# Audio tower, second layer: projection pieces, their way through DRAM and the rounding copy rearranged

### Which function is being tuned?

```python
# x (8, 375, 128) -> token layer -> (8, 371, 256); layer 0: attention and one-of-four experts; then layer 1:
xs = layernorm(x); xc = depthwise_conv3(xs); xc = xc + xc @ pe_w.T
q, k, v = (xc @ qkv_w.T) split, each .reshape(b, 16, s, 16), bfloat16    # a head is a run of rows, not of columns
scores = q @ k.T / 4                                       # rounded to bfloat16
o = softmax(scores) @ v; hidden = x + o.reshape(b, s, 256) @ out_w.T
# then: layernorm, gate over 32 experts, top 4, slots of 256 rows an expert, shared expert, weighted sum
```

### What does the change do?

Values are projected in slot 8 instead of 3 and 4, queries and keys in 3, 4 and 5, a tile each. SP writes queries and keys first, reads them back, and then does the same with the values; for sequence 0 the keys are read back by a DMA issued from ScalarE. The three score banks are 0, 1, 2, the spare ones 5 and 6, and one rounding copy takes all three. The third tap of the convolution goes to slot 1 and `pe` to 2, `back_to_rows` and `divide` to 3 and 4, statistics and normalisation of sequence m to 5 and 9, one-hot rows to 13, `cnt` and `place` to 14, `stage` and its copies to 13, 14, 15, 15, and the spreading of the values to 15; outputs and keys stand ahead of the marks in 12. On POOL the inverse deviations of the two sequences change places. Not shown below: the matching lines of `emptied`, `exponential`, `maxima1` and POOL, and the move of `cnt`.

```diff
+s_vw, s_vr = sem("s_vw"), sem("s_vr")
...
-USES = (("tr0", 1), ("tr1", 1), ("pe0", 1), ("pe1", 1), ("o0", -1), ("o1", -1), ("o2", -1), ("v", 1),
-        ("v2", 1), ("qk0", 1), ("qk1", 1), ("qk2", 1), ("t0", -1), ("t1", -1), ("p0", -1), ("p1", -1),
+USES = (("tr0", 1), ("tr1", 1), ("pe0", 1), ("pe1", 1), ("o0", -1), ("o1", -1), ("qk0", 1), ("o2", -1),
+        ("qk1", 1), ("qk2", 1), ("t0", -1), ("t1", -1), ("p0", -1), ("p1", -1), ("v2", 1), ("v", 1),
         ("x0", -1), ("x1", -1), ("g", -1), ("sg0", -1), ("sg1", -1), ("d0", -1), ("d1", -1),
-        ("cnt", -1), ("st0", 1), ("st1", 1), ("st2", 1), ("st3", 1))
+        ("st0", 1), ("st1", 1), ("cnt", -1), ("st2", 1), ("st3", 1))
...
 def spare(n):
-    return ps[:, (2, 6)[n % 2], :]
+    return ps[:, 5 + n % 2, :]
 
 def spare_bf(n, rows, cols):
-    return banks_bf((2, 6)[n % 2], rows, cols)
+    return banks_bf(5 + n % 2, rows, cols)
 
 def here(seq):
...
@@ -1277,6 +1277,18 @@
 xg0f = xg0[:, :, :].rearrange("p t n -> p (t n)")
 xsT = xg0f[:, 0:KC * SP].rearrange("p (k n) -> p k n", k=KC)
 res = xg0f[:, KC * SP:KC * SP + NT * C].rearrange("p (t n) -> p t n", t=NT)
+def write_out(sp, t, lo, hi, done):
+    m = P if t < NT - 1 else LAST
+    sp.dma_start(qkv_flat[lo:hi, t * P * C:(t * P + m) * C].rearrange("s (p c) -> p s c", c=C),
+                 qkvb[0:m, t, lo:hi, :]).then_inc(done, 16)
+
+def read_back(e, s, done):
+    src = qkv_flat[s, 0:S * C].rearrange("(h n) -> h n", h=H)
+    for a, m, w in ((0, HP - 1, NJ * HD), (HP - 1, 1, 2 * HD)):
+        e.dma_start(raw[a:a + m, s, :, 0:w],
+                    src[:, a * NJ * HD:a * NJ * HD + (m - 1) * NJ * HD + w]
+                    .rearrange("h (p n) -> p h n", n=w)).then_inc(done, 16)
+
 def load_rows_of(sp, dst, seq, done):
     sp.dma_start(dst[:, 0:2, :], middle[seq * S:seq * S + 2 * P, :].rearrange("(t p) c -> p t c", p=P)
...
             if here(q):
-                sp.wait_ge(s_v1c, 2 * (q + 1))
                 if q:
-                    sp.wait_ge(s_q1r, 96 * q)
+                    sp.wait_ge(s_q1r, 64 * q)
                 for t in range(NT):
                     sp.wait_ge(s_q1c, NT * q + t + 1)
-                    m = P if t < NT - 1 else LAST
-                    sp.dma_start(qkv_flat[:, t * P * C:(t * P + m) * C]
-                                 .rearrange("s (p c) -> p s c", c=C),
-                                 qkvb[0:m, t, :, :]).then_inc(s_q1w, 16)
+                    write_out(sp, t, 0, 2, s_q1w)
                 sp.wait_ge(s_q1w, 48 * (q + 1))
                 if q:
                     sp.wait_ge(s_sq, q)
                     sp.wait_ge(s_sk, q)
+                read_back(sp, 0, s_q1r)
+                if q:
+                    read_back(sp, 1, s_q1r)
+                    sp.wait_ge(s_vr, 32 * q)
+                sp.wait_ge(s_v1c, 2 * (q + 1))
+                for t in range(NT):
+                    write_out(sp, t, 2, 3, s_vw)
+                sp.wait_ge(s_vw, 48 * (q + 1))
+                if q:
                     sp.wait_ge(s_sv, q)
-                for s in range(3):
-                    for g in range(2):
-                        src = qkv_flat[s, 0:S * C].rearrange("(h n) -> h n", h=H)
-                        a, m = (0, HP - 1) if g == 0 else (HP - 1, 1)
-                        w = NJ * HD if g == 0 else 2 * HD
-                        sp.dma_start(raw[a:a + m, s, :, 0:w],
-                                     src[:, a * NJ * HD:a * NJ * HD + (m - 1) * NJ * HD + w]
-                                     .rearrange("h (p n) -> p h n", n=w)).then_inc(s_q1r, 16)
+                read_back(sp, 2, s_vr)
             if here(step):
                 for k in range(TOPK):
...
+                pe.wait_ge(s_rnd, x)
             for j in range(NJ):
-                if x:
-                    pe.wait_ge(s_rnd, NJ * (x - 1) + j + 1)
-                pe.matmul(ps[0:HP, SCORED[j], 0:HQ], qks[b % 2][r:r + 32, g, 0, j * HP:(j + 1) * HP],
-                          qks[b % 2][r:r + 32, g, 1, :], start=True, stop=True).then_inc(s_u1, 1)
+                mm = pe.matmul(ps[0:HP, j, 0:HQ], qks[b % 2][r:r + 32, g, 0, j * HP:(j + 1) * HP],
+                               qks[b % 2][r:r + 32, g, 1, :], start=True, stop=True)
+            mm.then_inc(s_u1, 1)
 
         def to_keys(x):
...
                     rows_to_columns(xn, q, f"tr{k}", k)
-            if slot == 1 and here(q):
+            if slot == 2 and here(q):
                 pe.wait_ge(s_cv, 3 * KC * (q + 1))
                 for o in range(KC):
                     n = spare_bank(q, f"pe{o}")
@@ -1430,19 +1441,17 @@
                         mm = pe.matmul(spare(n)[:, 0:SP], w_pe[:, k, o * P:(o + 1) * P], cv[:, k, :],
                                        start=(k == 0), stop=(k == KC - 1))
                     mm.then_inc(s_made, 1)
-            if slot == 2 and here(r):
-                for j in range(2):
-                    back_to_rows(r, j)
             if slot == 3 and here(r):
-                back_to_rows(r, 2)
+                back_to_rows(r, 0)
...
             if slot == 3 and here(q):
                 pe.wait_ge(s_xs, KC * (q + 1))
-                project(q, "v", xsT, w_qkv1, (0, 1), 2 * C, 3 * C)
+                project(q, "qk0", xsT, w_qkv1, (0,), 0, 2 * C)
+            if slot == 4 and here(r):
+                back_to_rows(r, 2)
             if slot == 4 and here(q):
-                project(q, "v2", xsT, w_qkv1, (2,), 2 * C, 3 * C)
-                project(q, "qk0", xsT, w_qkv1, (0,), 0, 2 * C)
+                project(q, "qk1", xsT, w_qkv1, (1,), 0, 2 * C)
             if slot == 5 and here(q):
-                project(q, "qk1", xsT, w_qkv1, (1,), 0, 2 * C)
                 project(q, "qk2", xsT, w_qkv1, (2,), 0, 2 * C)
             if slot == 6 and here(r):
                 pe.wait_ge(s_o1, NJ * (r + 1))
@@ -1457,6 +1466,9 @@
                 pe.wait_ge(s_tcD, r + 1)
                 project(r, "p0", xnT, w_out1, (0, 1), 0, C)
                 project(r, "p1", xnT, w_out1, (2,), 0, C)
+            if slot == 8 and here(q):
+                project(q, "v2", xsT, w_qkv1, (2,), 2 * C, 3 * C)
+                project(q, "v", xsT, w_qkv1, (0, 1), 2 * C, 3 * C)
             if slot == 9 and here(r):
                 pe.wait_ge(s_xn3, NT * (r + 1))
...
                 pe.wait_ge(s_took, r + 1)
                 n = spare_bank(r, "cnt")
                 for t in range(NT):
...
@@ -1517,17 +1529,16 @@
         def round1(x):
             if not 0 <= x < HEADS_ALL:
                 return
-            for j in range(NJ):
-                act.wait_ge(s_u1, NJ * x + j + 1)
-                if x >= 2:
-                    act.wait_ge(s_exp1, NJ * (x - 2) + j + 1)
-                act.copy(rounded[:, x % 2, j, :], ps[0:HP, SCORED[j], 0:HQ]).then_inc(s_rnd, 1)
+            act.wait_ge(s_u1, x + 1)
+            if x >= 2:
+                act.wait_ge(s_exp1, NJ * (x - 1))
+            act.copy(rounded[:, x % 2, :, :], ps[0:HP, 0:NJ, 0:HQ]).then_inc(s_rnd, 1)
 
         def exponential(x):
             if not 0 <= x < HEADS_ALL:
                 return
             act.wait_ge(s_max1, x + 1)
-            act.wait_ge(s_rnd, NJ * (x + 1))
+            act.wait_ge(s_rnd, x + 1)
             if x >= 2:
                 act.wait_ge(s_pk, x - 1)
...
                 act.copy(cin[:, 0, 1:S + 1], spare(n)[:, 0:S]).then_inc(s_cinA, 1)
-            if slot == 3 and here(q):
-                n = made(q, "v")
-                if q:
+            if slot in (3, 4, 5) and here(q):
+                n = made(q, f"qk{slot - 3}")
+                if q and slot == 3:
                     act.wait_ge(s_q1w, 48 * q)
-                act.copy(qkvb[:, 0:2, 2, :], spare(n).rearrange("p (t c) -> p t c", t=2)
-                         ).then_inc(s_v1c, 1)
-            if slot == 4 and here(q):
-                n = made(q, "v2")
-                act.copy(qkvb[:, 2, 2, :], spare(n)[:, 0:C]).then_inc(s_v1c, 1)
-            if slot in (4, 5) and here(q):
-                for t in ((0,), (1, 2))[slot - 4]:
-                    n = made(q, f"qk{t}")
-                    act.copy(qkvb[:, t, 0:2, :].rearrange("p s c -> p (s c)"), spare(n)
-                             ).then_inc(s_q1c, 1)
+                act.copy(qkvb[:, slot - 3, 0:2, :].rearrange("p s c -> p (s c)"), spare(n)
+                         ).then_inc(s_q1c, 1)
+            if slot == 5 and q == 0:
...
                 act.copy(xnT[:, 0, 0:HQ].rearrange("c (p j) -> c j p", j=NJ),
                          spare_bf(n, P, HQ).rearrange("c (j p) -> c j p", j=NJ)
                          ).then_inc(s_tcA, 1)
+            if slot == 8 and here(q):
+                n = made(q, "v2")
+                if q:
+                    act.wait_ge(s_vw, 48 * q)
+                act.copy(qkvb[:, 2, 2, :], spare(n)[:, 0:C]).then_inc(s_v1c, 1)
...
             if slot == 12 and here(q):
-                act.wait_ge(s_q1r, 96 * (q + 1))
+                act.wait_ge(s_q1r, 64 * (q + 1))
```

(55 more changed lines are left out.)

24 lines of the change are left out of this document (14 added, 10 removed).

### Where does the old version spend its time?

One profiled execution on the slowest core, in us unless ns is written; L12 is line 12 of the kernel. 1 busy time (PEld: TensorE's weight loads), 2 busy tenths in 40 slices (PEclk: granted clock), 3 DMA queues, 4 the chain that ended last, 5 costly groups with the idle time before them and its releaser, 6 DMA issues. The chain is left out here.

```text
span 1711.7 us, 25299 instructions
## 1 busy us (share of the span) xinstructions
PE 1353.3 (79%) x8844; PEld 961.7 (56%) x8844; DVE 1051.0 (61%) x2389; ACT 804.9 (47%) x1706; POOL 336.5 (20%) x380
## 2 busy tenths in 40 slices
PE   4889999999998826999943998978979888519910
PEld 3657566666665415888831555655656555318810
DVE  4666776776775422333331677887797888507767
ACT  0455555555556502222200778777777788103300
POOL 0000100101000024555320000320321311326610
PEclk8999999999999967999976769889789888659965
DMA  4000011000100104333201122232232240139777
GB/s 164 5 27 32 24 45 32 19 31 24 45 27 19 45 18 141 121 126 118 76 14 36 27 64 72 74 103 67 79 91 48 77 113 12 32 131 291 235 223 229
DMA packets 140873, 135.05 MB, mean 79 GB/s; under 512 B 58945, under 2 KB 124934, under 8 KB 138569
## 3 DMA queue, kind: packets, MB, share of 16 engines
q1 hardware_dynamic: 125244, 88.46, 17.8%
q0 software_dynamic: 14928, 40.40, 7.0%
q10 hardware_dynamic: 576, 4.58, 0.7%
HBM read 78.89 MB, written 62.96 MB: 83 GB/s over the span
## 5 line engine op out<-in xcount | busy, mean ns | idle before, releaser
L1534 ACT ACTIVATE wide<-wide,negm 124x371 bf16<-124x371 bf16 x384 | 208.1, 632 | 3.4 <-DVE negm L1631 3.4
L758 DVE TENSOR_REDUCE negm<-ps 128x3 f32<-128x1113 f32 x128 | 168.1, 1314 | 53.8 <-PE ps L486 53.6
L644 ACT ACTIVATE pT<-ps 128x384 f32<-128x384 f32 x306 | 139.5, 491 | 124.4 <-PE ps L505 123.7
L1524 ACT CAST wide<-ps 124x372 bf16<-124x372 f32 x384 | 156.6, 492 | 53.8 <-PE ps L1369 52.9
L1631 DVE TENSOR_REDUCE negm<-wide 124x3 f32<-124x1113 bf16 x128 | 166.8, 1303 | 7.1 <-ACT wide L1524 7.0
L503 PE MATMUL ps<-wide 99*128 99x384 bf16 x384 | 127.8, 333 | 12.8 <-ACT pT L644 10.5
L1382 PEld LDWEIGHTS ps<-cb,wide 124*124 124x124 bf16 (+1 forms) x1152 | 88.8, 153 | 53.7 <-issue 29.8
L1382 PE MATMUL ps<-cb,wide 124*124 124x124 bf16 (+1 forms) x1152 | 111.1, 245 | 8.1 <-DVE qr L1642 3.8
L379 POOL DMA_INDIRECT slots<-xg,slotu x96 | 96.0, 1000 | 96.3 <-DVE slotu L1729 68.6
L1640 DVE COPY qr<-ps 124x744 bf16<-124x744 bf16 x128 | 68.8, 537 | 73.2 <-PE ps L1382 73.0
L483 PE MATMUL ps<-wide 96*128 96x371 bf16 x384 | 105.7, 325 | 7.0 <-DVE negm L758 4.9
(11 more groups left out here) (309 smaller groups left out, 2835.0 us busy)
## 6 DMA issues: line engine op xcount, KB each, us to landing
wide<-parts SPq DMA_DIRECT2D x23, 640.0 KB, 5.0
wide<-w_expert SPq DMA_DIRECT2D x32, 384.0 KB, 4.0
slots<-cin SPq DMA_DIRECT2D x8, 1060.0 KB, 5.3
big<-slots SPq DMA_DIRECT2D x32, 265.0 KB, 4.2
parts<-zero SPq DMA_DIRECT2D x32, 256.0 KB
raw<-qkv_flat SPq DMA_DIRECT2D x24, 184.5 KB
halves<-xg SPq DMA_DIRECT2D x8, 512.0 KB
parts<-zero SPq DMA_DIRECT2D x32, 115.0 KB
```

The lines of the kernel that those rows point to most:

```text
L644: act.activation(probs0[x % PROBS][:, t, :], ps[:, 3 + c % 2, 0:SP], ACT.Exp, scale=SCALE).then_inc(s_exp, 1)
L758: dve.tensor_reduce(negm[:, :, h], ps[:, 0:3, 0:S], AX, ALU.max, negate=True).then_inc(s_max, 1)
L1524: act.copy(rounded[:, x % 2, j, :], ps[0:HP, SCORED[j], 0:HQ]).then_inc(s_rnd, 1)
L1534: act.activation(probs[:, x % 2, j, 0:S], rounded[:, x % 2, j, 0:S], ACT.Exp, bias=negm[0:HP, j, x % H:x % H + 1], scale=1.0).then_inc(s_e ...
```

### How fast was the old version?

| What | us |
|---|---|
| median of 3 runs | 1718.45 |
| the profiled execution | 1713.49 |
| its span | 1711.7 |
| TensorE busy in the span | 1353.3 |
| VectorE busy | 1051.0 |
| ScalarE busy | 804.9 |
| second layer's heads, first to last exponential | 949.2 to 1461.2 |

### What happened to the run time?

Change in run time: -1.6%.

The changed kernel takes 1691.72 us in the median of four runs (1691.06 to 1691.93), the kernel before 1717.43 us in four runs beside them (1715.9 to 1719.53): a ratio of 0.9844, 95% interval 0.9832 to 0.9855, so 26 us less. The profiled execution took 1691.06 us with a span of 1688.6 us, 23.1 us less than the span before (the profiled execution before lay 4 us under its median, this one 0.7).

The account below looks back on a forecast made before the run. No one engine bounds a 65 us round (TensorE busy 55.5, VectorE 53.6, ScalarE 49.2); the last engine in each slot does. Start -10.9, rounds -12, round 0 -3, round 7 -1, tail +1 take 1718.45 to 1692.5 us; range 1662 to 1716.

Parts of the forecast that it names:

- Start: Way into the stage: values leave the front, SP reads queries while ScalarE reads keys; -10.9 us, the values late next.
- the rival: First sequence's read-back: descriptors come at one rate for both issuers, so the start gives -5.1 for -10.9, total 1698; chance 0.08.
- T: Time at which the first sequence's reads can start, 919.3 us; keys and queries landing 11 us behind it would show the forecast wrong.
- Full rounds: Six rounds with one sequence entering and one leaving: -2.0 us each, -12 us in all, from slot-by-slot changes.
- The new wait: Slot 3: the first 512-wide projection waits some 1.35 us for VectorE's division to free its bank; slot 4.1 to 5.9 us.
- the marks' wait: Full rounds: TensorE's 3.2 us wait for the token marks doesn't vanish; some 1.8 us of it stay.
- Fused copy: Each head on ScalarE: one rounding copy near 1.1 us for three; worth nothing, bounds -14 to +10 us.
- Round 0: Round without a leaving sequence: its one 3.0 us wait for the raw rows goes, -3 us.
- Tail: End of the stage: outputs now go ahead of the marks, costing +1 us.
- Round 7: The last round, counted among the ends: -1 us.
- The slower rival: Slots 12 to 2: TensorE's half clock spreads, +4.7 us a full round, total 1732.5; decides at 4.3 a round; chance 0.12.
- VectorE the floor: Full rounds: VectorE's work is unchanged, so rounds stay and only the start gives, total 1708.5; chance 0.20.

Follow-up runs that it names:

- the second timing: The changed kernel itself, unedited, timed again beside three other kernels on the same chip: median 1693.5 us, six runs from 1690.48 to 1701.35.
- one edit more: Against the changed kernel, one back transpose and one division in each of slots 2, 3 and 4: 1688.36 us, ratio 0.9811.

### Why the prediction came out

- **Start: the step failed, the rival held.** "SP reads queries while ScalarE, idle there, reads keys: both are down at T + 5.8 + 1.4" is wrong: T + 12.6, and with SP alone 13.0. The low DMA share was read as room for a second issuer; it is a sign only that the 16 engines aren't the limit, not that the issuer's own sequencer is. The prediction's sign of being wrong, keys and queries 11 us behind T, was there. The Trainium skill, DMA: Bandwidth & Descriptors, section "Issuing engines are not separate DMA queues", says that DMAs of all issuers run on the same 16 engines and that a second issuer saves only the sequencer's time. Here that time was nearly the whole read, and the saving was 0.8 us: two planes took 10.79 us by two issuers and 11.60 by one. The rival's mechanism held but not its -5.1, which was counted to the second head's maxima by way of the values (T + 11.6 + 5.8). From the first projection it is -7.4 there, and -10.0 at the first head, which is what counts, since the kernel with the values a slot later gained nothing. At the first maxima of round 1 it is -14.1, where start and round 0 were forecast at -13.9: that the sum fits with keys 5.4 us later than forecast is luck.
- **Full rounds: direction right, size off**, -1.26 for -2.0. The new wait was placed and priced well (1.48 for 1.35) and is on the path, as the kernel without it shows, but slot 3 took 2.5 us more for 1.8. Slots 0 to 2 came to -1.0 together, as forecast, but the split of the convolution gave only 0.2 of it, as the kernel without it shows; the rest is the back transposes' leaving slot 2, and they stand in slot 3 now. Of the marks' wait 1.8 us a round were to stay; none did on the matmuls (0.3 on the weight loads), and slots 12 to 15 still gave 1.8 where 2.1 was forecast. A wait's length isn't its price. The early normalisation is worth 1.3 in all, for it takes VectorE's work out of slots 14 and 15; marks and normalisation together, 2.5 us, then pay for most of the 3.6 that slots 3 and 8 cost. The prediction also took the window from 1073 to 1461 for the six full rounds; it holds five of them and round 7, so the convolution's wait was 12.0 us and not 9.6.
- **Fused copy: nothing**, as forecast.
- **Round 0**: -4.0 for -3. **Tail**: +5.2 for +1. Placing a slot later is what costs, through VectorE's order and through `xg`: with placing in slot 13 and the marks ahead of the outputs the tail takes 61.6 us again (no run parts these two). Half clock comes with it (the projection of 4.22 us for 2.84).
- **Round 7**: -5.9 for -1, and not safely the change's. Some 3.5 to 4.3 us of it are the clock (0.96 for 0.86), and in these kernels round 7 takes between 47.5 and 63 us with it. Why the clock fell less here stays open. Without these 4.9 us and the 2.0 of the untouched stage the spans would differ by 16 us; in the second timing the median of 1693.5 stands 24 us under that of the kernel before (1717.64).
- **The slower rival** did not come, though its mechanism is there: of the 2.8 us for which TensorE is busy longer in six rounds, at most 1.5 are more half clock, 0.3 a round of the 4.3 from which it would decide. The rule that stood with it, TensorE: Matmul & The Clock Gate, "Part 4: PE-mode transpose" of the Trainium skill, says that the full clock doesn't engage for transposes; from 1386 to 1422 the kernel after runs heads with their transposes at 1.00, so this trace doesn't bear it out for a mixture with other matmuls.
- **VectorE the floor**: its 328 us are unchanged, and the rounds still went from 66.4 to 65.1 and, with one edit more, to 63.5. It was no floor at this place.

The fastest kernels are the one with one back transpose in each slot (1688.4 us) and the same with the keys read by SP and round 7's scores doubled (1687.8); their intervals reach over that of the changed kernel in its first timing, so the 3 to 4 us are likely and not certain. The shorter rounds (63.49 and 63.66 us for 65.13) are seen in the two profiled executions alone.

### What carries over to other kernels?

Cut the time by slots before pricing a wait that goes: here TensorE lost 31 us of two named waits, and the rounds 7.6 us. The work of the engine that is last in a slot sets the price. Moving the marks was worth 1.2 us a round where their wait was 3.2, and moving the normalisation 1.3 where its wait was 0.3. Of two steps that take the same bank in turn, the second should not stand in the slot in which the first is emptied late. Before counting on a second issuer, ask what rate the descriptors come at; here, with reads in pieces of 96 bytes, the way to be sooner was to put fewer of them in front. And before crediting an edit with a part of the span, look whether that part also moves between two runs of one kernel.

### What did the hardware show that was not expected?

- Two engines issuing DMAs at once slow each other: a plane of 184.5 KB took SP alone 5.8 us, and 9.39 and 10.79 us when SP and ScalarE each issued one, at a DMA share of 0.27.
- The granted clock fell to 0.50 and stayed there over 18 us in which TensorE was busy for the whole time, and where in a round it falls differs from kernel to kernel. Round 7 took 47.5 us at a mean clock of 0.96 and 63.0 us at 0.69, with 13 matmuls more of 296.
- A kernel whose first four runs lay within 0.9 us spread over 11 us in its next six.
